# Third parts on another engine, key stacking over two queues, and unread products on PE ahead of batch 0

**Profiler page.** One profiled execution on the slowest core, in us unless ns is written; L12 is line 12 of the kernel. 1 busy time (PEld: TensorE's weight loads), 2 busy tenths in 40 slices (PEclk: granted clock), 3 DMA queues, 4 the chain that ended last, 5 costly groups with the idle time before them and its releaser, 6 DMA issues.

```text
span 1316.0 us, 22986 instructions
## 1 busy us (share of the span) xinstructions
PE 1198.8 (91%) x8301; PEld 632.4 (48%) x8301; DVE 867.7 (66%) x1379; ACT 706.4 (54%) x1490; POOL 530.2 (40%) x864
## 2 busy tenths in 40 slices
PE   6698998899899999989999998899988998988998
PEld 5234354335435333543543354335324565657887
DVE  4776767687687777767787777687734233336676
ACT  3055756565565656556655656565661344434553
POOL 2412202334145142424424242334351766677770
PEclk9589999999999999999999999999998999999999
DMA  3860643726064333515442551625033898964552
GB/s 111 106 176 13 97 116 106 120 38 183 15 85 105 117 53 57 149 49 73 96 138 35 75 149 50 109 37 156 41 145 148 259 283 256 271 201 122 171 176 79
DMA packets 125361, 156.78 MB, mean 119 GB/s; under 512 B 13665, under 2 KB 105921, under 8 KB 124737
## 3 DMA queue, kind: packets, MB, share of 16 engines
q1 hardware_dynamic: 115216, 129.08, 39.9%
q0 software_dynamic: 9216, 25.18, 6.9%
q10 hardware_dynamic: 816, 1.05, 0.2%
HBM read 59.31 MB, written 57.93 MB: 89 GB/s over the span
## 4 chain that ended last, share of the span: by engine, by line
PE 62%; DVE 18%; ACT 5%; issue 5%; POOL 5%; DMA 3%; SPq 2%; POOLq 0%; DVEq 0%; ACTq 0%
PE ps_o L1141 11%; PE ps_a L1123 9%; DVE rowmax L829 9%; PE ps_d L320 7%; PE ps_d L1101 7%; POOL rows L358 4%; PE ps_d L1103 4%; PE ps L1519 3%; PE ps L1510 3%; PE ps L1500 3%; PE ps_a L320 3%; PE ps L320 3%; SPq L464 2%; DVE rest L863 2%; PE ps_d L327 2%
## 5 line engine op out<-in xcount | busy, mean ns | idle before, releaser
L829 DVE TENSOR_REDUCE rowmax<-ps_d 128x1 f32<-128x640 f32 (+3 forms) x512 | 506.4, 1019 | 102.0 <-PE ps_d L1104 95.7
L709 ACT ACTIVATE shared<-ps_a 128x512 f32<-128x512 f32 (+1 forms) x1020 | 457.7, 521 | 213.9 <-PE ps_a L1123 208.3
L1123 PE MATMUL ps_a<-qs,ks 98*128 98x512 bf16 (+1 forms) x1020 | 278.0, 345 | 7.4 <-ACT shared L709 7.0
L1101 PE MATMUL ps_d<-ks,qs 96*128 96x512 bf16 x512 | 203.9, 398 | 46.5 <-DVE rowmax L829 24.5
L1141 PE MATMUL ps_o<-shared,v_sb 128*17 128x512 f32 (+3 forms) x2048 | 232.9, 524 | 8.9 <-ACT pv_sb L765 4.7
L1123 PEld LDWEIGHTS ps_a<-qs,ks 98*128 98x128 bf16 x1020 | 78.4, 98 | 211.7 <-ACT shared L709 134.0
L1103 PE MATMUL ps_d<-ks,qs 96*128 96x128 bf16 (+3 forms) x512 | 158.1, 309 | 0.0
L643 POOL TENSOR_TENSOR carrier_p<-half 128x1 f32<-128x1 f32 x128 | 25.1, 196 | 322.0 <-ACT shared L709 322.0
L1470 DVE COPY o_out<-ps 128x512 f32<-128x512 f32 (+1 forms) x71 | 48.9, 688 | 107.5 <-PE ps L1523 107.5
L1104 PE MATMUL ps_d<-maskb,identb 128*128 128x128 bf16 x512 | 115.8, 226 | 0.0
L652 POOL TENSOR_TENSOR work<-rest,work 128x1024 bf16<-128x1024 f32 x24 | 51.1, 2130 | 158.6 <-DVE work L865 158.6
(11 more groups left out here) (175 smaller groups left out, 1731.5 us busy)
## 6 DMA issues: line engine op xcount, KB each, us to landing
ks<-work SPq DMA_DIRECT2D x192, 128.0 KB, 4.7
y_in<-sorted_in SPq DMA_DIRECT2D x70, 256.0 KB, 4.1
qs<-work SPq DMA_DIRECT2D x192, 64.0 KB, 4.4
sorted_in<-zeros SPq DMA_DIRECT2D x18, 512.0 KB, 4.1
sorted_in<-zeros SPq DMA_DIRECT2D x12, 640.0 KB, 6.5
sorted_out_q<-o_out SPq DMA_DIRECT2D x23, 256.0 KB, 4.3
sorted_out_k<-o_out SPq DMA_DIRECT2D x23, 256.0 KB, 4.6
sorted_out_v<-o_out SPq DMA_DIRECT2D x23, 256.0 KB, 3.8
```

What stands on the lines that cost most here:

```text
L709: act.activation(probs[:, u % 3, h, c:N], a_slot(own, ("e", u, h))[:, c:N], ACT.Exp, scale=SCALE1).then_inc(a_done, 1)
L829: dve.tensor_reduce(rowmax[:, h // HG, t, h % HG:h % HG + 1], s[:, 0:N + P * (t + 1)], AX.X, ALU.max, negate=True).then_inc(d_done, 1)
L1101: pe.matmul(s[:, 0:N], q, ks[0:SK, h, 0:N], start=True, stop=True)
L1123: pe.matmul(s[:, c:N], ks[0:SK + 2, HG * g + h, tiles(jt)], qs[0:SK + 2, HG * g + h, c:N], start=True, stop=True).then_inc(a_full, 1)
```

**Timings so far.**

- profiled execution: 1317.82 us, span 1316.0 us
- PE busy: 1198.8 us (91%)
- DVE, ACT, POOL busy: 867.7, 706.4, 530.2 us
- mean granted TensorE clock: 0.974
- chain that ended last: PE 62%, DVE 18%, ACT 5%, issue 5%, POOL 5%, DMA 3%, SP's queue 2%
- PEclk, first eight of 40 slices: 9 5 8 9 9 9 9 9

**Task.**

```python
def _L0_xattn_ref(x, mem, Wq, Wkv, Wout, bout):
    q = x @ Wq
    kv = jnp.concatenate((mem, x), axis=1) @ Wkv
    k, v = jnp.split(kv, 2, axis=-1)
    ...                                   # 16 heads of 16 columns
    dots = jnp.einsum('bhid,bhjd->bhij', q, k) * scale
    dots = jnp.where(mask[None, None], -jnp.inf, dots)
    attn = jax.nn.softmax(dots, axis=-1)
    out = jnp.einsum('bhij,bhjd->bhid', attn, v)
    ...
    return out @ Wout + bout

def _L0_ffn_ref(x, ...):
    q, k, v = _fff(x, q_...), _fff(x, k_...), _fff(x, v_...)   # 16 leaves, each row goes to one
    attn = jax.nn.softmax(jnp.einsum('bqd,bkd->bqk', q, k) * scale, axis=-1)
    return jnp.einsum('bqk,bkd->bqd', attn, v)

x = x + _L0_xattn_ref(_layernorm(x), ctx_1024, ...)
x = x + _L0_ffn_ref(_layernorm(x), ...)
```

**Patch.** DVE computes the three third parts of the front before batch 0, right behind the second ones; POOL waits for its own earlier memsets in their place. Three of the six key transfers of the first stack are issued by ACT, ahead of its copies of the values. PE runs products whose result nobody reads: three of f32 with 512 columns ahead of the query projection, five behind the values, and two of bf16 with 512 columns ahead of each score tile but the first. They all write `ps_o`, which the first unit overwrites.

```diff
-                def stack(g, sides="qk"):
+                def stack(g, sides="qk", pairs=PAIRS):
...
-                    for n, (qp, kp) in enumerate(PAIRS):
+                    for n, (qp, kp) in enumerate(pairs):
...
                 stack(0, "q")
                 sp.wait_ge(parts_done, 2)
-                stack(0, "k")
+                stack(0, "k", PAIRS[0:3])
                 stack(1)
...
-                for n in range(3):
-                    third_part(0, n)
+                pool.wait_ge(route_set, 5)
                 pool.wait_ge(parts_done, 3)
                 pool.memset(ks[SK:SK + 2, :, :], 1.0).then_inc(ones_set, 1)
...
                 for key in FRONT:
                     front(at0, key)
+                act.wait_ge(parts_done, 2)
+                for n in range(3, len(PAIRS)):
+                    act.dma_start(ks[DH * n:DH * (n + 1), 0:HG, :],
+                                  parts[0:HG * DH, PAIRS[n][1], 1, :]).then_inc(stacked[0], 16)
                 for n in range(len(V_TILES)):
                     values(at0, n)
...
                         dve.tensor_copy(parts[:, 1, n, :], rest[:, :]).then_inc(part2_done, 1)
+                        if at[0] == "before":
+                            dve.wait_ge(part2_done, n + 1)
+                            dve.tensor_tensor(parts[:, 2, n, :], rest[:, :], parts[:, 1, n, :],
+                                              ALU.subtract).then_inc(parts_done, 1)
...
+                def warm_up(count):
+
+                    for _ in range(count):
+                        pe.matmul(ps_o[:, :], identf[:, :], identf[:, :].unsqueeze(1).broadcast_to([P, T, P]), start=True,
+                                  stop=True)
+
...
                 front(at0, ("xT",), 0)
+                pe.wait_ge(dve_setup, 1)
+                warm_up(3)
                 pe.wait_ge(w_split, 1)
                 front(at0, ("q",), 0)
...
-                pe.wait_ge(dve_setup, 1)
                 pe.wait_ge(node_loaded, 16 * 3)
                 pe.wait_ge(pool_setup, 2)
+                warm_up(5)
                 pe.wait_ge(dve_setup, 3)
                 for n in range(LEAD):
+                    if n > 0:
+                        for _ in range(2):
+                            pe.matmul(ps_o[:, :], identb[0:SK, :], qs[0:SK, 0, 0:N], start=True, stop=True)
                     row_scores(at0, (0, n))
```

**Effect.** Run time went down by 0.66%.

| | before | changed |
|---|---|---|
| median of six runs each | 1320.89 us (1317.07 to 1323.55) | 1312.43 us (1307.15 to 1315.68) |
| ratio | | 0.9934, 95% interval 0.9908 to 0.996 |
| profiled execution, span | 1316.0 us | 1313.7 us |
| mean granted TensorE clock | 0.974 | 0.985 |

The kernel is 8.5 us faster in the medians, and the interval leaves out 1. The two profiled spans are only 2.3 us apart: the profiled execution of the kernel before (1317.82 us) is one of its fastest, that of the changed kernel (1315.47 us) the second slowest of its six. So I looked for the place where the time is won and the place where that pair loses it. The statistics of each next batch's rows (one small DVE instruction a batch) serve as milestones. The second one starts at 85.65 us before and at 76.55 us after the change: 9.1 us.

A forecast was written before the change was run, and what follows sets the result against it. Ahead of batch 0 the kernel is bound by a chain of projections, splitting, DMA stacking of keys, then score tiles. Terms 3.5 + 1.7 + 3 = 8.2 us off 1322.1 give about 1314 us, range 1307 to 1320.

The forecast's parts named there:

- first term: Stretch before the score tiles: the stack of keys lands earlier, counted as 3.5 us.
- the second: The 28 score tiles: with the clock held at full, DVE alone sets them, counted as 1.7 us.
- the third: First unit, 70 to 78 us: PE at full clock instead of 0.50, up to 4 us less, counted as 3.
- The stack of keys comes earlier: Ahead of the tiles: keys' parts ready near 28.5, last issue moves from 34.35 to about 30.5; 3.5 us counted.
- The products ahead of the query projection come out even: Query projection: warming products may delay it, but its 12 products took 4.78 us at a slow rate; no net change.
- The tiles: Score tiles: about 3.5 us of DVE idle in 30 us, some kept by the two extra products per tile; 1.7 counted.
- the discount: Score tiles: the two extra products per tile keep some of about 3.5 us of DVE idle, leaving 1.7 us.
- The first unit: From 70 to 78 us PE is busy throughout at 0.50; full clock saves up to 4 us, 3 counted.
- The rival, POOL's memset holding DVE up: 13.75 us memset holds DVE to near 45 us, tiles start 5 us later, about 1325 us; chance of slower 0.07.

**Why the prediction was right in its sum and wrong in two of its terms.**

The main cause of the gain is TensorE's clock. Before, PE went to half clock ahead of the 28 score tiles (granted 0.50, 1.2 GHz) at 37 us and stayed there to about 78 us; with the change it is at full clock (1.00, 2.4 GHz) throughout. The unread products alone, put on the kernel before with nothing else of the change, start the statistics of the next batch's rows, the first mark behind the changed stretch, 6.9 us earlier (85.65 to 78.8 us) and give a time ratio of 0.9955 (0.9939 to 0.9971). The third parts on DVE and the second queue alone, without any product, bring 2.4 us (83.2 us; 0.9974, 0.9955 to 0.9993). The whole change is 9.1 us ahead at that point (76.55 us), and 8.5 us in the medians, 1320.89 to 1312.43. The forecast was 1314 us, with 8.2 us won. That the sum came so near is in part luck: its first term was 1.6 us too large, the second 3.0 too small and the third 0.5 too large, and these errors largely cancel.

**The stack of keys comes earlier: 3.5 us counted, 1.93 measured (39.88 to 37.95 us).** This term was mis-sized. The keys' third part does come 2.9 us earlier (30.54 to 27.64). Of that about 1.7 are DVE's, which needs 1.23 us for what took POOL 2.15: without any unread product it came at 28.85 us, near the forecast 28.5. The failed step was to take the last issue as what sets the landing. The first stack of keys is 6 x 128 KB = 768 KB, and between 31 and 37 us in the changed kernel the DMA engines' share is 1.10 at 129 GB/s: an estimate from these two is about 6 us for the data alone. In the change the tiles begin 10.3 us after the first key issue (27.66 to 37.95), before 8.7 us (31.15 to 39.88). With all six issues back on one queue the first tile came at 37.40 us, no later than on two; two executions with the same code up to that tile lie 0.9 us apart (37.95 and 37.04), so the 0.55 us say nothing more. ACT's issues also put off its values, by 2.3 us (27.84 to 30.13) where 1.5 was forecast, and with them PE's five unread products: they end at 37.48 us, close before the first tile, against 35.45 with one queue. The Trainium skill's page "DMA: Bandwidth & Descriptors" has the rule in "Rules for kernel authors": spreading transfers over issuing engines does not raise bandwidth, since they run on the same DMA engines, and saves only issue time. The runs agree: about 1 us of issue time saved, nothing of the landing.

**The products ahead of the query projection come out even: they did not.** The projection started 0.49 us later (16.11 to 16.60 us), but its 12 products took 3.31 us instead of 4.78, and ACT's first copy of it came 0.97 us earlier (20.92 to 19.95). In one other execution with these three products that copy came at 20.90 us, as late as before, so the gain is not there each time. How much of the 1.93 us is theirs stays open: with the products alone, and the stack as it was, the first tile came 1.3 us earlier (38.55 us), but with the third parts on DVE and two queues and no product it came at 37.90 us, as early as with the whole change.

**The tiles: 1.7 us counted, 4.67 measured (30.48 to 25.81 us).** The mechanism was right, DVE alone sets the pace at full clock, and the size was too small. The step that failed is the discount. The forecast read 3.5 us of DVE idle time out of the tiles, from its share between 50 and 70 us, and then took half of it away for the two unread products ahead of each tile. Those cost DVE nothing: at full clock a pair takes 0.60 us in the timeline and fits into the about 1 us in which DVE reduces the other slot. DVE's idle time in front of the maxima of 768, 896 and 1024 columns went from 3.4 us to 0.0, and from the start of the first maximum to the end of the last it is 26.8 us instead of 31.1: 4.3 us, where the forecast had read 3.5 and counted half.

**The first unit: 3 us counted, 2.50 measured**, from the first key scores to the next rows' statistics (15.29 to 12.79 us). PE is busy for all of the 8 us that it was at half clock here (70 to 78 us). The five kernels that reached this stretch at full clock took 12.8 us, and the three without products ahead of the tiles, at half clock, 14.8 to 15.3.

**The rival, POOL's memset holding DVE up: it did not happen.** The fear was that POOL's 13.75 us memset of the keys' last two rows, now starting as DVE copies the mask, would hold DVE until it ends. DVE copied the mask at 31.03 us in 0.22 us, and the memset ran from 31.10 to 44.94 us, while DVE began its maxima at 38.47 and did not pause. While the memset ran, DVE's subtraction for the output weights, two inputs in SBUF, took 0.69 us; before, beside POOL's subtraction, it took 2.33 us. The Trainium skill's page "SBUF — State Buffer", section "Who interferes with whom", says that a DVE instruction with two SBUF inputs contends with a GpSimd instruction that reads SBUF and not with one that only writes it. Both measurements agree with it. What a DVE copy would do that starts after the memset, the runs do not show.

**Which products matter.** The forecast spoke of holding the clock as one thing. The runs part it in two. Without the two products ahead of each tile, but with the eight f32 ones, PE enters the tiles at full clock and loses it about 5 us later, having worked 3.21 of the 5 us; the tiles take 29.44 us instead of 25.81, and the next rows' statistics come 4.7 us behind the whole change. With the two products ahead of each tile but without the f32 ones the clock falls in the wait and is back 6.4 us after the first tile: the tiles take 28.60 us, and the statistics come 2.1 us behind (one run). With two products behind the values instead of five the tiles take 28.57 us (one run). The Trainium skill's page "TensorE: Matmul & The Clock Gate" describes in "A second HAM failure mode: psum-queue depth-cycling" a kernel whose PE pauses briefly between groups while it cycles through PSUM banks, and whose clock falls and rises again. The tiles on two PSUM slots behind DVE, without unread products between them, are such a case as far as the fall goes; here it stayed at 0.50 up to the first unit.

The gain in one pair of profiles (2.3 us) is not the gain of the change. Far behind it that pair loses 6.8 us again: 2.4 us in the second batch, where the clock dips deeper (0.61 for 0.82 in a window of 8 us), and 3.2 us in the leaf layers, where the clock is 1.00 in both and the cause stays open. The profile of the kernel before is one of its fastest executions (1317.82 us beside a median of 1320.89), which is why the medians are compared.

**What to carry to other kernels.**

A stretch in which PE feeds a slower engine over a few PSUM slots can lose the clock without any long wait in front (here from 1.00 to 0.50 about 5 us into the tiles); look at the granted clock of that stretch, not at the mean (0.974 here), and ask what it costs the slower engine in waits. The unread products cost nothing here where PE was waiting anyway, and both were needed, those that fill the wait in front and those in the gaps inside; check with the idle time of the engine behind them, which went to 0.0 here. Before splitting issues over queues, divide the bytes by the GB/s of that window: here that was about 6 us beside 3.80 us of issues, and the landing did not move. And before a difference of a few tenths is put down to an edit, look at what two profiles of the same code differ by at that place: 0.9 us at the first tile, while the tiles' stretch repeats to 0.01 us.

**What was not expected of the hardware.**

- Once at half clock, PE stayed there for 41 us while busy for 33.41 of them (37 to 78 us, kernel before), and came back within the first unit, where it was busy all the time from 70 us on. With the two products ahead of each tile it came back sooner: 3.4 us after it fell (39.0 to 42.4 us) on the kernel before, and 6.8 us after it fell in two other kernels (37.0 to 43.7 and 37.8 to 44.6 us).
- The granted clock in the windows reads 1.00 from 12 to 20 us, yet the query projection's 12 products (from 16 us on) took 4.78 us in the kernel before and 3.31 us behind three products more, while the six that follow took 1.54 and 1.52 us, the same in both to 0.02 us. The column does not show the slow rate at the start; the mean duration does.
- In no kernel did the first tile start less than about 8.6 us after the keys' first issue: 8.6 to 8.7 us in the three with one queue, 9.0 to 10.3 us in the five with two.
